# Transformer block: constants loaded in another order, attention steps and projection pieces re-scheduled

### What is the reference?

```python
def attn(x, Wq, Wk, Wv, Wo, bo):                 # H = 16 heads of 64
    q, k, v = heads(x @ Wq), heads(x @ Wk), heads(x @ Wv)
    scores = einsum('bhqd,bhkd->bhqk', q, k) - slopes[:, None, None] * dist
    scores = where(causal, -inf, scores)
    a = softmax(scores / sqrt(64))
    return merge(einsum('bhqk,bhkd->bhqd', a, v)) @ Wo + bo
def ffn(x, w1, b1, w2, b2):
    h = fix8(x @ w1 + b1)                        # round to multiples of 1/256
    h = fix8(piecewise_linear_gelu(h))
    return fix8(h @ w2 + b2)
x = x + layernorm(attn(layernorm(x)))
out = x + layernorm(ffn(layernorm(x)))
```

### What does the change do?

- The identity is loaded second, right behind row block 0, on a semaphore of its own; the transposes wait for it alone and no longer for all constants. The constants of the bias rows are loaded behind the norm.
- The staging of x moves to the place where `ctx` will lie, so K and Q of pairs 0 and 1 can both be written during the norm. The weights of pairs 0 and 1 are loaded at row blocks 2 and 10.
- From row block 9 on, 4 pieces (not 3) are issued per row block, of pair 0 or, where its rows are not there yet, of pair 1. What is left is not drained behind the norm: it goes into the attention.
- Attention steps of a pair go by row group, then head (before: head, then row group).
- All the pieces left are spread by estimated cost over all steps but the last 42, and may run ahead of their pair; a pair's pieces start once the pair two before has ended.
- The mask of a step is queued on VectorE one loop turn (two steps) later, so behind the evictions issued in between.
- The bias arithmetic on VectorE, 16 operations in a row before the attention, goes one by one into the loop. The load of `wos` follows it. The load of `w2s` starts once the last projection piece is issued.

```diff
-    xst = [sb(f"xst{i}", D, F32, (R2 if i < 4 else R3 - 8 * K) + i * 4 * K) for i in range(4)]
-    xst += [sb(f"xst{i}", D, F32, (R3 + 8 * K if i < 6 else R3 + 16 * K) + (i - 4) * 4 * K) for i in range(4, 8)]
+    xst = [sb(f"xst{i}", D, F32, R0 + i * 4 * K) for i in range(NX)]
...
-        t_load = {t: dma("sync", xst[t][:], x_d[t * 128:(t + 1) * 128, :], f"x{t}") for t in range(NX - 1)}
+        t_load = {0: dma("sync", xst[0][:], x_d[0:128, :], "x0")}
+        t_id = dma("sync", ident[:], ident_d, "id")
+        for t in range(1, NX - 1):
+            t_load[t] = dma("sync", xst[t][:], x_d[t * 128:(t + 1) * 128, :], f"x{t}")
         t_c = None
-        for dst, src in ((ident, ident_d), (mask, mask_d), (biasT, bias_d), (cfac, cfac_d),
-                         (zcol, zcol_d), (sel, sel_d), (b1s, b1_d)):
+        for dst, src in ((cfac, cfac_d), (zcol, zcol_d), (mask, mask_d), (biasT, bias_d)):
             t_c = dma("sync", dst[:], src, "cl")
-        for i in range(3):
-            t_c = dma("sync", bt[0][i:i + 1, :], bo_d, "cl")
-            t_c = dma("sync", bt[1][i:i + 1, :], b2_d, "cl")
...
-        t_w = {0: load_w(0), 1: load_w(1)}
+        t_w = {}
...
-                    after=[tn, pTfree[t % 4], t_c] if c == 0 else (), inc=(c == 7))
+                    after=[tn, pTfree[t % 4], t_id] if c == 0 else (), inc=(c == 7))
...
-        steps = [(hp, hh, g, j) for hp in range(HP) for hh in range(2) for g in range(NG)
+        steps = [(hp, hh, g, j) for hp in range(HP) for g in range(NG) for hh in range(2)
                  for j in range(4 * g + 4)]
...
+            p_t[i] = t
+
+        def masked(i):
+            hp, hh, g, j = steps[i]
             if j >= 4 * g:
-                t = put("vector", lambda io: io.tensor_tensor(
+                c0 = (j - 4 * g) * 128
+                P3 = P[i % 6][:].rearrange("p (o c) -> p o c", o=2)
+                p_t[i] = put("vector", lambda io: io.tensor_tensor(
                     out=P3[:, :, c0:c0 + 128], in0=P3[:, :, c0:c0 + 128],
                     in1=mask[:].rearrange("p (o c) -> p o c", o=2), op=ALU.mult),
-                    after=[t, t_c], inc=True)
-            p_t[i] = t
+                    after=[p_t[i], t_c], inc=True)
...
+        def pieces(n, blocks):
+
+            nonlocal gen
+            for _ in range(n):
+                if gen is None:
+                    can = [hp for hp in (0, 1) if hp in t_w and units[hp] and units[hp][0][0] < blocks]
+                    if not can:
+                        return
+                    gen = units[can[0]].pop(0)[2]
+                if next(gen) != 1:
+                    gen = None
+
         for t in range(32):
...
+            if t in (2, 10):
+                t_w[t // 10] = load_w(t // 10)
             pend = (t, k, t_r)
-            if t % 8 == 1 and t > 8:
-                unit_gen = itertools.chain(*ublk[t // 8 - 1])
             if t > 8:
-                for _ in range(3):
-                    next(unit_gen, None)
+                pieces(4, (t - 1) // 8)
         ln_b(*pend)
-        for u in [unit_gen] + ublk[3]:
-            for _ in u:
+        if gen:
+            for _ in gen:
                 pass
...
+        todo = [(hp, n, u) for hp in range(HP) for _, n, u in units[hp]]
+        left_of = {hp: len(units[hp]) for hp in range(HP)}
+        rest = sum(n for _, n, _ in todo)
+        t_w2 = None
+        until = len(steps) - 42
+        time_left = sum(cost(i) for i in range(until))
+        gen, quota = None, 0.0
+
+        def next_piece(i):
+
+            nonlocal gen
+            if gen is None:
+                if not todo or i - 4 < (todo[0][0] - 1) * per:
+                    return 0
+                gen = todo.pop(0)
+            if next(gen[2]) != 1:
+                hp, gen = gen[0], None
+                left_of[hp] -= 1
+                if left_of[hp] == 0 and hp + 2 < HP:
+                    t_w[hp + 2] = load_w(hp + 2, [("t", cnt["t"])])
+                return 2
+            return 1
+
         for i in range(0, len(steps), 2):
...
             qk(i)
             expo(i)
             qk(i + 1)
             expo(i + 1)
-            spent += cost(i) + cost(i + 1)
-            while hp + 1 < HP and done < 81 * spent / tot:
-                more = next(gen, None)
-                done += 1
-                if more != 1:
+            if i:
+                masked(i - 2)
+                masked(i - 1)
+            if i >= 8 and bias_ops:
+                t_b1 = put("vector", bias_ops.pop(0), after=[t_b1], inc=True)
+                if not bias_ops:
+                    t_brow = t_b1
+                    t_wo = dma("gpsimd", wos[:], wo_d, "wo", [t_brow])
+            if rest > 0:
+                quota += rest * (cost(i) + cost(i + 1)) / max(time_left, 1.0)
+                time_left -= cost(i) + cost(i + 1)
+            while quota >= 0.5:
+                more = next_piece(i)
+                if more == 0:
+                    quota = min(quota, 1.0)
+                    break
+                quota -= 1
+                rest -= 1
+                if more == 2:
                     break
             if i >= 4:
                 av(i - 4)
                 av(i - 3)
-            if i % per == per - 2 and hp + 1 < HP:
-                for _ in gen:
-                    pass
+            if rest == 0 and t_w2 is None:
                 proj_end = ("t", cnt["t"])
...
```

More of the change, by code:

```diff
@@ L147, in build_nc @@
     NX = 8
-    xst = [sb(f"xst{i}", D, F32, (R2 if i < 4 else R3 - 8 * K) + i * 4 * K) for i in range(4)]
-    xst += [sb(f"xst{i}", D, F32, (R3 + 8 * K if i < 6 else R3 + 16 * K) + (i - 4) * 4 * K) for i in range(4, 8)]
+    xst = [sb(f"xst{i}", D, F32, R0 + i * 4 * K) for i in range(NX)]
     xl = [sb(f"xl{i}", D, BF16, r + (16 + 2 * i) * K) for i in range(4)]
-    bt = [sb(f"bt{i}", D, F32, R0 + i * 4 * K) for i in range(3)]
-    bh = [sb(f"bh{i}", D, BF16, R0 + (12 + 2 * i) * K) for i in range(3)]
+    bt = [sb(f"bt{i}", D, F32, R2 + i * 4 * K) for i in range(3)]
+    bh = [sb(f"bh{i}", D, BF16, R2 + (12 + 2 * i) * K) for i in range(2)]
     w2s = sb("w2s", 32 * 1024, BF16, R1)
@@ L289, in build_nc @@
         pjn = {"i": 0}
-        pjs = {"banks": pj_a, "free": [None, None]}
+        pjs = {"banks": pj_a, "free": [None, None], "ev": "scalar"}
         ksn = {"i": 0}
@@ L295, in build_nc, with proj_units @@
         att_end = {}
-        def proj_units(hp, ev):
+        def proj_units(hp):
             pb = hp % 2
@@ L319, in kq @@
                         yield 1
-                if ev == "scalar":
+                if pjs["ev"] == "scalar":
                     t = put("scalar", lambda io: io.copy(out=kst[s][:], in_=pj[b][:]),
@@ L357, in v @@
                         h = hp * 2 + hh
-                        if ev == "scalar":
+                        if pjs["ev"] == "scalar":
                             t2 = put("scalar", lambda io, hh=hh, h=h: io.activation(
                                 out=dst[:, :, hh], in_=src[:, :, hh], func=AF.Copy,
-                                scale=cfac[:, h:h + 1]), after=[t, gate()], inc=True)
+                                scale=cfac[:, h:h + 1]), after=[t, t_c, gate()], inc=True)
                         else:
@@ L364, in v @@
                                 out=dst[:, :, hh], in0=src[:, :, hh], scalar1=cfac[:, h:h + 1],
-                                scalar2=None, op0=ALU.mult), after=[t, gate()], inc=True)
-                elif ev == "scalar":
+                                scalar2=None, op0=ALU.mult), after=[t, t_c, gate()], inc=True)
+                elif pjs["ev"] == "scalar":
                     t2 = put("scalar", lambda io: io.copy(out=dst, in_=src), after=[t, gate()], inc=True)
@@ L383, in zfill @@
                 v_t[hp, "z"] = t
-                yield 1
+                yield 0
             us = []
             for blk in range(NG):
-                us += [kq("k", blk), kq("ko", blk), kq("q", blk), v(0, blk), v(1, blk)]
-            us.insert(3, zfill())
+                us += [(blk, 4, u) for u in (kq("k", blk), kq("ko", blk), kq("q", blk), v(0, blk), v(1, blk))]
+            us.insert(3, (0, 1, zfill()))
             return us
@@ L425, in expo @@
                 func=AF.Exp, bias=biasT[:, col:col + 1], scale=0.125),
-                after=[qk_t[i], Pfree[p]], inc=True)
+                after=[qk_t[i], Pfree[p], t_c], inc=True)
             Sfree[s] = t
+            p_t[i] = t
+        def masked(i):
+            hp, hh, g, j = steps[i]
             if j >= 4 * g:
-                t = put("vector", lambda io: io.tensor_tensor(
+                c0 = (j - 4 * g) * 128
+                P3 = P[i % 6][:].rearrange("p (o c) -> p o c", o=2)
+                p_t[i] = put("vector", lambda io: io.tensor_tensor(
                     out=P3[:, :, c0:c0 + 128], in0=P3[:, :, c0:c0 + 128],
                     in1=mask[:].rearrange("p (o c) -> p o c", o=2), op=ALU.mult),
-                    after=[t, t_c], inc=True)
-            p_t[i] = t
```

(62 more changed lines are left out.)

### What does the profiler show before the change?

The page is one execution under the profiler, slowest core; times in us unless marked ns, Lnnn a source line. Parts: engine busy times, 40 slices in busy tenths (PEclk is TensorE's granted clock), DMA queues, the critical chain, the costliest instruction groups (busy, mean ns, idle before and its releaser), DMA issues.

```text
span 1321.0 us, 27248 instructions; the slowest of 8 cores (1319.3 to 1321.0 us)
## 1 busy us (share of the span) xinstructions
PE 1166.6 (88%) x11209; PEld 642.9 (49%) x11328; DVE 769.1 (58%) x1697; ACT 1016.6 (77%) x1290; POOL 153.2 (12%) x341
## 2 busy tenths in 40 slices
PE   1788999999999999999977897667999999999996
PEld 1554655655655655656634454222444444444443
DVE  5994333334333333333322497699888888888842
ACT  1658989999899998989999587688777777777710
POOL 3540000000100000000010254000000000100010
PEclk9899999999999999999998998899999999999998
DMA  9874142342524332111196376533234333343211
GB/s 243 249 173 80 26 73 47 60 81 46 85 51 75 62 53 48 31 26 26 34 153 104 96 224 192 148 91 89 79 118 129 105 107 109 105 127 120 80 65 64
DMA packets 62728, 127.90 MB, mean 97 GB/s; under 512 B 9478, under 2 KB 26118, under 8 KB 61964
## 3 DMA queue, kind: packets, MB, share of 16 engines
q1 hardware_dynamic: 53756, 100.98, 26.8%
q0 software_dynamic: 8848, 25.17, 12.6%
HBM read 117.73 MB, written 25.17 MB: 108 GB/s over the span
## 4 chain that ended last, share of the span: by engine, by line
PE 65%; ACT 17%; DVE 12%; issue 3%; DMA 2%; SPq 2%; POOL 1%; DVEq 0%; POOLq 0%; ACTq 0%
PE pO L827 17%; PE pF L755 13%; PE pjb L314 11%; ACT P L423 11%; PE acc L447 7%; PE S L408 7%; PE pjb L346 6%; PE pW L616 2%; DVE kst L324 2%; SPq L95 1%; DVE xl L270 1%; DVE bst L234 1%; DVE bst L235 1%; ACT cu L770 1%; ACT g L788 1%
## 5 line engine op out<-in xcount | busy, mean ns | idle before, releaser
L423 ACT ACTIVATE P<-S,biasT 128x1024 bf16<-128x1024 f32 (+3 forms) x640 | 580.5, 996 | 54.8 <-PE S L408 50.9
L755 PE MATMUL pF<-xl2T,w1s 128*128 128x512 bf16 x1004 | 256.8, 381 | 30.8 <-ACT cu L770 26.5
L827 PE MATMUL pO<-w2s,hq 128*128 128x512 bf16 x1002 | 250.4, 379 | 1.2
L408 PE MATMUL S<-Q,K 64*128 64x512 bf16 (+3 forms) x1280 | 183.0, 354 | 19.7 <-ACT P L423 16.3
L447 PEld LDWEIGHTS acc<-V,P 128*128 128x128 bf16 x4352 | 165.4, 98 | 67.2 <-DVE ctx L466 20.9
L447 PE MATMUL acc<-V,P 128*128 128x66 bf16 x4352 | 187.2, 194 | 7.2 <-DVE ctx L466 6.8
L314 PE MATMUL pjb<-xlT,W 128*128 128x512 bf16 x609 | 161.9, 382 | 33.3 <-DVE V L363 15.6
L755 PEld LDWEIGHTS pF<-xl2T,w1s 128*128 128x128 bf16 x1024 | 98.1, 98 | 159.2 <-ACT cu L770 41.0
L429 DVE TENSOR_TENSOR P<-P,mask 128x256 bf16<-128x256 bf16 x256 | 74.6, 292 | 154.9 <-ACT P L423 150.3
L827 PEld LDWEIGHTS pO<-w2s,hq 128*128 128x128 bf16 x1024 | 100.2, 98 | 120.8
L785 ACT ACTIVATE g<-cs 128x512 f32<-128x512 int32 x128 | 80.5, 629 | 69.3 <-DVE cs L777 69.2
(11 more groups left out here) (78 smaller groups left out, 1011.7 us busy)
## 6 DMA issues: line engine op xcount, KB each, us to landing
w1s<-w1bf SPq DMA_DIRECT2D x128, 256.0 KB, 2.7
xst<-x_full SPq DMA_DIRECT2D x32, 512.0 KB, 9.6
K<-kst SPq DMA_DIRECT2D x128, 64.0 KB, 2.0
Q<-kst SPq DMA_DIRECT2D x128, 64.0 KB, 2.0
w1bf<-w POOLq DMA_DIRECT2D x32, 256.0 KB, 4.0
w2s<-w POOLq DMA_DIRECT2D x8, 1024.0 KB, 29.0
xin<-x_full SPq DMA_DIRECT2D x16, 512.0 KB, 5.3
x2scr<-x SPq DMA_DIRECT2D x16, 512.0 KB, 3.8
```

The lines of the kernel that those rows point to most:

```text
L408: t = put("tensor", lambda io, o=o, r0=r0: io.matmul(S[s][:, o * 512 + c0:(o + 1) * 512], K2[pb][hh][r0:r0 + 64, j * 128:(j + 1) * 128], Q ...
L423: t = put("scalar", lambda io: io.activation(out=P3[:, :, c0:512], in_=S[s][:].rearrange("p (o c) -> p o c", o=2)[:, :, c0:512], func=AF.E ...
L755: t = put("tensor", lambda io, c=c: io.matmul(pF[b][:], w1s[n % 4][:, c * 128:(c + 1) * 128], xl2T4[:, NG - 1 - g, c, :], start=(c == 0), ...
L827: put("tensor", lambda io, ft=ft, hf=hf: io.matmul(pO[b][:, hf * 512:(hf + 1) * 512], slot_of(g, ft, tl), w2s[:, ft * 1024 + hf * 512:ft * ...
```

### How long did it take before?

| | us |
|---|---|
| median of 3 runs | 1323.94 |
| the runs | 1323.94, 1323.75, 1424.76 |
| profiled execution | 1322.57, span 1321.0 |

### Did it help?

Run time went down by 3.2%.

The median fell from 1323.85 to 1281.19 us, a ratio of 0.9679 with a 95% interval of [0.9657, 0.9701]. The ratio leaves out the one slow run of each kernel (1424.76 and 1443.72 us). The forecast was 1283 us, in a range of 1260 to 1312. The profiled execution after has a span of 1278.9 us.

The account below looks back on a forecast made before the run. It held that in attention TensorE, with the projection pieces, holds ScalarE up by about a tenth. 1324 - 37 (attention) - 10 (norm, first masks) + 3 (w2s) = 1280, stated as 1283 us for waits that may remain; range 1260 to 1312.

Parts of the forecast that it names:

- Fewer pieces in a step take 0.04 us of TensorE off it: Attention steps with pieces: 0.93 projection pieces a step instead of 1.01, taking 0.04 us of TensorE work off each step.
- 0.94 us a step for 598 steps, and 37 us off the attention: Attention: 598 steps at 0.94 us plus 42 without pieces at 0.895 make 600 us, against about 637 before.
- Masks later let VectorE empty the bank sooner: Attention: masks queued later shorten TensorE's 25.5 us of waits for VectorE to empty the one bank; no separate gain given.
- The norm loses 8 us, and the first masks of the attention 2: Before attention: no drain and an earlier start save 8 us despite 12 us of added pieces; moved bias operations save 2.
- The late load of w2s costs 3 us: Output projection: the load of w2s now runs into it and gives 3 us back.
- The way to slower: Steps keep 0.998 us, set by engine order; norm grows 12 us, output projection loses 5: about 1337 us; slower 0.05.

### Why was the prediction right?

The main cause: two parts of the change each took about 19 us off the attention, and the norm gave 10 more. Queuing the masks later, alone on the kernel before, shortened the attention from 636.7 to 617.0 us and the kernel by 18 us. Placing the pieces elsewhere took it, with the masks later, from 622.5 to 603.4 us. The new order of the steps lies between, at a loss: with masks later it and the small rest of the change (identity, bias operations, times of loads) take the attention from 617.0 to 622.5 us. So -19.7 + 5.5 - 19.1 = -33.3 us, of 637. The shares hold for this order of adding the parts: taken out of the finished change, the later masks are worth 41 us (1322.3 against 1281.2), since the new order makes early masks dearer.

- *Fewer pieces in a step take 0.04 us of TensorE off it.* This held. With the whole change but the old placement TensorE was busy for 505.92 of 520 us, 0.95 us a step; with the new placement for 475.89 of 500, 0.90 (with about 1% of its matmul records missing). The 560 steps beside pieces took 549 us in the first, 0.98 each; the 598 in the second take 562, 0.94 each. What of this comes from pieces moved into the norm, and what from pieces moved into the last pair, was not separated.
- *0.94 us a step for 598 steps, and 37 us off the attention.* The 598 steps took 562.3 us, as forecast (562.1), but the attention lost only 33. The gap lies in the last 42 steps, without pieces: 41.1 us and not 37.6. They were priced at 0.895 us, where the row that this was read from has 75 exponentials in 68 us, 0.907; and the last 42 steps are dearer than the last 80 of before: by the code 12 of the 42 lie on the diagonal, where most steps are shorter, and there it was 32 of 80. ScalarE is busy for 39.3 of those 41.1 us.
- *Masks later let VectorE empty the bank sooner.* Right in kind, and worth more than the forecast gave it: it had 0.058 us a step from both, of which 0.04 was the load of pieces. Alone on the kernel before, the masks later took 0.03 us a step (562 to 544 us for 560 steps). The forecast took all 25.5 us that TensorE idled ahead of the K and Q pieces for waits on VectorE's evictions; 19.0 of them were. And the later masks carry the rest: with the mask put back at once the whole change fell to nothing, 1322.3 us against 1323.85 before. With that same early mask on GpSimd it was 1280.05 us, so what costs is that an eviction stands behind a mask in VectorE's queue. The Trainium skill (TensorE: Matmul & The Clock Gate, section on the array's architectural detail) calls the queues of ScalarE and VectorE strictly first in, first out. The trace agrees for VectorE: with the new order of steps alone, VectorE, idle since 299.0 us, began to empty a bank that was full at 302.1 us only at 303.6, behind two masks.
- *The order of the steps.* The forecast gave it no price. It has one: alone, with masks at once, it made the kernel 23 us slower, since the waits of TensorE for the bank grew from 24.7 us to 44.5. Here the forecast had luck: with the later masks, which came in the same change, the order and the small rest of the change together cost the attention 5.5 us. What the order is needed for can be read from the code and was not tried: pieces of a pair may come late, since a group of rows then needs only its own blocks of K and V.
- *The norm loses 8 us, and the first masks of the attention 2.* The norm alone gave 10.0 us to the first scores, against 8. The parts are rough, for such times scatter by some 3 us. The identity loaded second is worth 3.1 us alone: VectorE kept the norm's pace in both kernels, and idled 10.3 us in place of 13.3. With the old placement and all else new the first scores came at 91.6 us, so the other changes ahead of the attention, the later loads of weights and constants among them, give about 3.5 more. The new placement gives the last 3.4: the drain of pair 0, 10.6 us, shrinks to 2.5, while with the added pieces the last transposes come 4.7 us later (81.0 to 85.7), where the forecast had 12. The 2 us for the masks fit the trace before, where the bias operations hold VectorE until 102.9 us and TensorE waits 2.8 us for the first eviction; no run changed this alone.
- *The late load of w2s costs 3 us.* About 1, and not clear of the scatter: the stages behind the attention take 586.4 to 587.3 us in the three kernels with the late load, and 585.2 to 587.0 in the five where it starts some 74 us before the attention ends and not 40.
- *The way to slower*, that the order of the engines and not TensorE's load sets a step, was the right fear: if the masks are not moved, a step with pieces takes 1.01 us (604 us for 598), though TensorE has fewer pieces in it.

### What carries over to other kernels?

Where one PSUM bank is filled and emptied in turn, look at what stands ahead of the eviction in its engine's queue: an operation that waits for a slower engine makes an idle engine hold up TensorE. Queue such an operation when its input is there, or on another engine, before moving load about; a new order of steps can make these waits dearer (24.7 to 44.5 us here), and is judged only together with them. Spread the side work over all steps of the stage, the last ones too: there TensorE had been busy for only 48 of 68 us.

### What did the runs show that was not expected?

- The same instructions in the order row group, then head, took 23 us more (1347.4 us); TensorE's waits for the bank, 19.8 us longer, are most of it.
- A mask took 688 ns on GpSimd and 289 on VectorE, and the kernel was as fast (1280.05 and 1281.19 us): the four steps between a mask and its use (about 3.8 us) hold more than that. The Trainium skill (GPSIMD Engine Reference, section on engine selection) sends elementwise work on a tile to VectorE and calls GpSimd about 2 times slower for two inputs. The trace agrees on the price, 2.4 times here; on the choice it does not, since with the mask at once VectorE took 42 us more than GpSimd. Queued two steps later, VectorE did as well.
